# One block for a three-stage graph kernel, with early node rows and late weights moved in the DMA queue

**Profile.** How to read it: one execution, slowest core, us unless ns; L and a number is a source line. 1 busy time by engine, 2 the same in 40 slices (tenths; PEclk the granted TensorE clock), 3 DMA queues, 4 the chain that set the end, 5 groups by cost and what they waited for, 6 DMA issues and landing times. The chain is left out here.

```text
span 2607.9 us, 54153 instructions
## 1 busy us (share of the span) xinstructions
PE 2501.4 (96%) x14435; PEld 2143.1 (82%) x14435; DVE 2336.2 (90%) x4740; ACT 1842.0 (71%) x3546; POOL 1874.8 (72%) x1613
## 2 busy tenths in 40 slices
PE   6887599999999999999999999999999899999999
PEld 5666488888888888888888888888887688888888
DVE  6877599999999999999999999999998588888888
ACT  3444488888888888888898988989897333333332
POOL 6777599999999999999999999999999100000000
PEclk9999799999999999999999999999999899999999
DMA  7995334343333434343433334343432799999996
GB/s 272 354 353 208 134 122 160 140 159 147 149 149 148 158 142 155 145 160 138 159 147 151 147 149 156 144 154 145 161 134 91 271 377 377 381 375 377 376 382 257
DMA packets 152447, 541.28 MB, mean 208 GB/s; under 512 B 18710, under 2 KB 20104, under 8 KB 152398
## 3 DMA queue, kind: packets, MB, share of 16 engines
q1 hardware_dynamic: 141480, 515.50, 51.9%
q0 software_dynamic: 9504, 24.39, 3.0%
q10 hardware_dynamic: 1414, 0.83, 0.1%
HBM read 272.53 MB, written 269.70 MB: 208 GB/s over the span
## 5 line engine op out<-in xcount | busy, mean ns | idle before, releaser
L1285 PE MATMUL banks<-MLH,wTH 128*128 128x512 f32 x1568 | 545.2, 393 | 3.2 <-DVE MLH L1337 3.2
L891 POOL TENSOR_TENSOR wL<-w,wH 128x1024 fp32r<-128x1024 f32 x196 | 471.4, 2405 | 2.8 <-ACT wH L1029 2.7
L1286 PE MATMUL banks<-MLH,wTL 128*128 128x256 f32 x1568 | 440.0, 281 | 0.0
L1364 ACT ACTIVATE wTH<-wTg 128x2048 fp32r<-128x2048 f32 x98 | 188.0, 1918 | 351.3 <-PE banks L1286 351.3
L906 POOL TENSOR_TENSOR w<-e,erec 128x1024 f32<-128x1024 f32 x196 | 374.4, 1910 | 0.3 <-DVE erec L986 0.3
L1285 PEld LDWEIGHTS banks<-MLH,wTH 128*128 128x128 f32 x1568 | 295.2, 188 | 68.7 <-ACT MLH L1382 3.5
L1079 PE MATMUL banks<-CL,yTH 128*128 128x512 f32 x784 | 326.2, 416 | 4.2 <-DVE yTL L991 4.1
L1097 PE MATMUL banks<-wL,yH 128*128 128x512 f32 (+1 forms) x784 | 326.3, 416 | 2.6 <-POOL wL L891 2.6
L1099 PE MATMUL banks<-wH,yL 128*128 128x512 f32 (+1 forms) x784 | 312.0, 398 | 0.0
L1080 PE MATMUL banks<-CH,yTL 128*128 128x512 f32 x784 | 310.0, 395 | 0.0
L1081 PE MATMUL banks<-CH,yTH 128*128 128x512 f32 x784 | 309.5, 395 | 0.0
(11 more groups left out here) (203 smaller groups left out, 6698.2 us busy)
## 6 DMA issues: line engine op xcount, KB each, us to landing
wT_s<-wT SPq DMA_DIRECT2D x196, 512.0 KB, 3.2
wTg<-wT_s SPq DMA_DIRECT2D x98, 1024.0 KB, 7.1
nbr<-fill SPq DMA_DIRECT2D x98, 512.0 KB
ns<-nbr SPq DMA_DIRECT2D x98, 512.0 KB, 4.9
x_s<-x SPq DMA_DIRECT2D x98, 512.0 KB, 2.7
x1g<-x_s SPq DMA_DIRECT2D x98, 512.0 KB, 9.0
xs<-in_x SPq DMA_DIRECT2D x97, 512.0 KB, 3.8
out_x<-res SPq DMA_DIRECT2D x97, 512.0 KB, 6.0
```

The costliest lines, as they stand in the source:

```text
L891: pool.tensor_tensor(wL[:, r2, :], w[:, r2, :], wH[:, r2, :].bitcast(F32), ALU.subtract).then_inc(wL_ready, 1)
L1285: pe.matmul(to[:, :], wTH[:, r, at], MLH[:, k, :], start=(k == 0), stop=False)
L1286: last = pe.matmul(to[:, D:2 * D], wTL[:, r, at], MLH[:, k, D:2 * D], start=False, stop=(k == HC - 1))
```

**Old kernel.**

| | value |
|---|---|
| median of 3 runs | 2610.11 us |
| the profiled execution, its own time | 2610.24 us |
| its span in the trace | 2607.9 us, 54153 instructions |
| TensorE matmul / weight load busy | 2501.4 us (96%) / 2143.1 us (82%) |
| VectorE busy | 2336.2 us (90%) |
| ScalarE busy | 1842.0 us (71%) |
| GpSimd busy | 1874.8 us (72%) |
| DMA | 541.28 MB, mean 208 GB/s |
| granted TensorE clock | 0.984 of full speed |

**Task.**

```python
# graph layer, on h = layernorm(x)
neigh_mean = segment_sum(h[src], dst) / maximum(deg, 1)
out = relu(concatenate([h, neigh_mean], -1) @ W + b)
x = x + out / maximum(norm(out), 1e-12)
# attention layer, on y = layernorm(x), 8 heads, 64 slices of width 64
w = softmax((y @ W_x + b_x) @ W_slice + b_slice) / temp)     # per node and head
slice_token = einsum('nc,ng->gc', y @ W_fx + b_fx, w) / (w.sum(nodes) + 1e-5)
q, k, v = slice_token @ W_q, slice_token @ W_k, slice_token @ W_v
out_slice = softmax(q @ k.T * SCALE) @ v
x = x + einsum('gc,ng->nc', out_slice, w) @ W_out + b_out
```

**Patch.** The three blocks become one; each engine runs the code of the three stages one after the other, and where a block's end held it back, it waits on a semaphore. The tiles of the first node rows (`xs`) and some that go with them are kept free of the edge stage's tiles, so that four groups of `x` are loaded at the end of the fills. The nine weight loads move from the tenth fill to behind the last. Node rows and neighbour rows have a semaphore each, and VectorE waits for the neighbour rows just ahead of the sum that uses them. The last split of weights on VectorE (`part_fx`) moves into the final steps of the edge loop. Several semaphores of the edge stage are merged.

```diff
 def run_steps(engine, items, lag, unroll, peel, step, between=()):
...
     for s in range(full * unroll, items + lag):
         step(s // unroll, s % unroll)
+        if s in between:
+            between[s]()
...
 (edge stage, SyncE)
-                run_steps(sp, GROUPS, 2, 2, 5, fill_step, {9: late_weights})
-                sp.wait_ge(late, 9 * 16)
+                run_steps(sp, GROUPS, 2, 2, 5, fill_step)
+                late_weights()
+                for g in range(4):
+                    sp.dma_start(flat(xs[:, g]), row(x_g, g)).then_inc(x_in[g], 16)
                 for i in range(RING):
-                    sp.wait_ge(scattered_rows[i], 16 * len(range(i, CHUNKS, RING)))
+                    sp.wait_ge(rows_done[i], 16 * len(range(i, CHUNKS, RING)))
...
 (edge stage, VectorE)
                 run_steps(v, CHUNKS, OUT_LAG, U, 1, edge_step, {4: part_centre, 12: part_w1, 14: part_scale,
-                                                                15: part_split})
-                part_fx()
+                                                                15: part_split, 100: part_fx})
...
 (pair stage, SyncE)
-                        else:
+                        elif not isinstance(g, int) or g >= 4:
                             sp.dma_start(flat(xs[:, r]), row(x_g, g)).then_inc(x_in[r], 16)
-                        sp.dma_start(flat(ns[:, r]), row(nbr_g, g)).then_inc(x_in[r], 16)
+                        sp.dma_start(flat(ns[:, r]), row(nbr_g, g)).then_inc(ns_in[r], 16)
...
 (pair stage, VectorE)
-                        v.wait_ge(x_in[gslot], turn * 32 + 32)
+                        v.wait_ge(x_in[gslot], turn * 16 + 16)
...
                         v.wait_ge(pow_ready, n + 1)
+                        v.wait_ge(ns_in[gslot], (turn + (j - 1) // 8) * 16 + 16)
                         v.wait_ge(z_done, n + 1)
...
 (pair stage, TensorE)
                 pe.wait_ge(ones_y, 6)
+                pe.wait_ge(c_read, 1)
                 for k in range(KC):
                     pe.matmul(bank[BS + k][:, :], zero_bf[:, 0:P], zero_bf[:, :], start=True, stop=False)
...
                         if isinstance(n, int) and n == 0:
+                            pe.wait_ge(weights_split, 1)
+                            pe.wait_ge(products_made, CHUNKS)
...
 (output stage; the same at the head of the other engines)
-            @block.vector
-            def _(v):
+            def on_vector(v):
+                v.wait_ge(sums_in, PAIRS)
+                v.wait_ge(wT_ready, 2 * PAIRS)
...
+        early = ctx.enter_context(ExitStack())
+        xs, bn, mv, squares, roots, xTH, xTL, z = early_tiles(early)
+        with ExitStack() as stage:
+            edge_sync, edge_scalar, edge_gpsimd, edge_vector, edge_tensor = edge_stage(stage)
+        with ExitStack() as stage:
+            pair_sync, pair_scalar, pair_gpsimd, pair_vector, pair_tensor = pair_stage(stage)
+        early.close()
+        out_sync, out_scalar, out_gpsimd, out_vector, out_tensor = output_stage(ctx)
+
+        block = ctx.enter_context(nc.Block())
+
+        @block.sync
+        def _(sp):
+            edge_sync(sp)
+            pair_sync(sp)
+            out_sync(sp)
```

More of the change, by code:

```diff
@@ L137, in build, with early_tiles, edge_stage @@
         minus_half = sb("minus_half", [P, 6])
-        with ExitStack() as stage:
+        x_in = [sem(f"x_in{i}") for i in range(4)]
+        rows_done = [sem(f"rows_scattered{i}") for i in range(RING)]
+        weights_split = sem("weights_split")
+        c_read = sem("c_banks_read")
+        late = sem("late_weights_in")
+        products_made = sem("products_ready")
+        sums_in = sem("token_sums_in")
+        wT_ready = sem("wT_ready")
+        wT_out = [sem(f"wT_out{i}") for i in range(4)]
+        def early_tiles(stage):
+            xs = sb("xs", [P, 4, TILES, D], stack=stage)
+            bn = sb("bn", [P, 2, 2, 2, 6], stack=stage)
+            mv = sb("mv", [P, 2, 2, 2, 2], stack=stage)
+            squares = sb("squares", [P, 2, 6], stack=stage)
+            roots = sb("roots", [P, 4, 6], stack=stage)
+            xTH = sb("xTH", [P, 2, 2 * D], F32R, stack=stage)
+            xTL = sb("xTL", [P, 2, 2 * D], F32R, stack=stage)
+            z = sb("z", [P, 2, 2 * D], stack=stage)
+            return xs, bn, mv, squares, roots, xTH, xTL, z
+        def edge_stage(stage):
             PIECE = SLOTS // 4
@@ L164, in build @@
             flag = sb("flag", [1, 1], I32, stack=stage)
[L165 to L171, removed]
             rank4 = sb("rank4", [P, 4], stack=stage)
@@ L192, in build @@
             key = sb("key", [P, RING], stack=stage)
+            xp = sb("xp", [P, 4, D + 2], stack=stage)
+            with ExitStack() as sort:
+                raw_i = sb("raw_i", [P, 2, SORT_CHUNKS], I32, stack=sort)
+                raw = sb("raw", [P, 2, SORT_CHUNKS], stack=sort)
+                all_i = sb("all_i", [P, PIECE], I32, stack=sort)
+                all_f = sb("all_f", [P, 4, PIECE], stack=sort)
+                place = sb("place", [P, PIECE], stack=sort)
+                before = sb("before", [P, PIECE], stack=sort)
+                edge_id = sb("edge_id", [P, 4, SORT_CHUNKS], stack=sort)
             xg = sb("xg", [P, RING, D], stack=stage)
@@ L199, in build @@
             e_term = sb("e_term", [P, RING], stack=stage)
-            xp = sb("xp", [P, 4, D + 2], stack=stage)
             equal = sb("equal", [P, 4, P], stack=stage)
@@ L226, in build @@
             chunks_scattered = sem("chunks_scattered")
-            again = sem("sorted_edges_in")
             order_done = sem("order_done")
[L229 to L235, removed]
+            edge_rows = sem("edge_rows")
+            rows_turned = sem("edge_rows_turned")
+            gnn_summed = sem("gnn_column_sums")
+            gnn_centred = sem("gnn_centred")
             wx_turned = sem("wx_turned")
@@ L249, in build @@
             gathered = [sem(f"rows_gathered{i}") for i in range(RING)]
-            scattered_rows = [sem(f"rows_scattered{i}") for i in range(RING)]
             e_stats = sem("edge_bn_stats")
@@ L262, in build @@
             count_ready = sem("r_count_ready")
-            product_ready = sem("products_ready")
             U = RING
-            block = stage.enter_context(nc.Block())
             def by_row(source, first, rows, width):
@@ L274, in build @@
             ROUNDS = 3
+            CLEARED, ALL_CLEARED = 7, 13
             ROOT_STEPS = 2 + 3 * ROUNDS
@@ L288, in four_at, with on_sync @@
                 return n, r, size
-            @block.sync
-            def _(sp):
+            def on_sync(sp):
                 last = CHUNKS - 1
@@ L317, in fill_step, with on_scalar @@
                         sp.dma_start(row(nbr_g, turn * 2 + j), flat(fill[:, :, :])).then_inc(written[j], 16)
-                run_steps(sp, GROUPS, 2, 2, 5, fill_step, {9: late_weights})
-                sp.wait_ge(late, 9 * 16)
+                run_steps(sp, GROUPS, 2, 2, 5, fill_step)
+                late_weights()
+                for g in range(4):
+                    sp.dma_start(flat(xs[:, g]), row(x_g, g)).then_inc(x_in[g], 16)
                 for i in range(RING):
-                    sp.wait_ge(scattered_rows[i], 16 * len(range(i, CHUNKS, RING)))
-            @block.scalar
-            def _(act):
+                    sp.wait_ge(rows_done[i], 16 * len(range(i, CHUNKS, RING)))
+            def on_scalar(act):
                 last = CHUNKS - 1
@@ L375, in _, with on_gpsimd @@
                 run_steps(act, CHUNKS, SUM_LAG, U, 1, step)
-            @block.gpsimd
-            def _(pool):
+            def on_gpsimd(pool):
                 pool.memset(dst_r[:, :], NO_NODE).then_inc(filled, 1)
                 pool.memset(src_r[:, :], 0).then_inc(filled, 1)
-                pool.memset(ws2[:, :, :], 0.0).then_inc(ws_cleared, 1)
+                pool.memset(ws2[:, :, :], 0.0).then_inc(consts, 1)
                 pool.memset(ident[:, :], 0.0).then_inc(consts, 1)
@@ L394, in _ @@
                                    base=0, pattern=[[0, 1]], channel_multiplier=1).then_inc(selected, 1)
-                pool.memset(ones_bf[:, :], 1.0)
                 pool.memset(minus_half[:, :], -0.5)
[L397 to L402, removed]
+                pool.memset(xp[:, :, D:D + 1], 1.0).then_inc(consts, 1)
+                pool.memset(xp[:, :, D + 1:D + 2], 0.0).then_inc(consts, 1)
+                pool.memset(src_i[:, CHUNKS:WIDTH], 0).then_inc(consts, 1)
+                pool.memset(tgt_i[:, CHUNKS:WIDTH], 0).then_inc(consts, 1)
+                pool.memset(need_i[:, CHUNKS:WIDTH], 1).then_inc(consts, 1)
+                pool.memset(keys[:, CHUNKS:WIDTH], 0.0).then_inc(consts, 1)
                 pool.wait_ge(flag_ready, 1)
@@ L422, in _ @@
                         pool.wait_ge(ranked, q + 1)
-                    pool.wait_ge(raw_in, 2 * 16)
+                    pool.wait_ge(kept, 5 * 16)
                     pool.memset(spare[:, 0:1], 0.0).then_inc(chunks_scattered, 1)
```

(136 more changed lines are left out.)

32 lines of the change are left out of this document (11 added, 21 removed).

**Predicted.** The prediction placed the gain in GpSimd's idle time in the edge stage and the turn to pairs, with the long pair and output stages outside: 4.1 + 6.4 + 1 = 11.5 us off 2610.1, or 2598.5 us, range 2592 to 2606.

**After the run.** About level: a run takes 0.42% less time than it did.

The changed kernel takes 2599.93 us (median of 6 runs, 2599.04 to 2601.47) against 2610.09 us before (6 runs, 2609.5 to 2615.16). The ratio is 0.9958, with a 95% interval of 0.9947 to 0.9968: 10.2 us less. The profiled execution took 2599.06 us, its span is 2596.6 us, 11.3 us shorter than the span before.

A forecast was written before the change was run, and what follows sets the result against it.

The forecast's parts named there:

- the weight loads: Edge stage: nine late weight loads delay the fills behind them, GpSimd idles ahead of three scatters; moving them saves 4.1 us.
- the turn: From edges to pairs: with node rows resident, the first z comes about 6.4 us earlier, near 283.6 instead of 290.13.
- the pair behind it: Start of the pair stage: the next pair, already turned, comes perhaps 1 us earlier still.
- The neighbour load: At the turn: still waits for scatters to land, issues 0.8 us earlier, at 279.5; adding its 4.2 us gives 283.7.
- The start of TensorE: At the turn: with node rows resident, at an estimated 278, two us after the last scatter's issue, for the memsets.
- its way to z: At the turn: TensorE needs the same 5.6 us from its start to the first z, about 283.6.
- The rival: Pair stage: VectorE's new wait for neighbour rows lengthens each of 196 pairs by 0.08 us, 2614 us; slower had 0.05.
- the third stage starts as before: Turn from the pair stage to the output stage: no change in its start, so no gain counted there.

**Why the prediction was right, and where a step of it failed.**

Forecast were 2598.5 us, faster, from three terms: 4.1 us for the weight loads, 6.4 us for the turn, 1 us for the pair behind it. Measured were 2599.93 us. The direction and the range held, and the two large terms came out at 4.16 and 6.80 us in the profile, but several steps to them were wrong, and part of the agreement is luck.

**The main cause is the turn from edges to pairs**: 6.8 of the 11.3 us between the two profiles. From the end of the last scatter's issue to the first z (VectorE's first sum with neighbour rows) it fell from 14.14 to 7.34 us, and it was 7.34 or 7.35 us in all four executions that were traced with the whole turn as changed, while the scatters before it ended anywhere from 271.83 to 292.80. With the single block and its semaphores alone it was 10.33 us, so this part gives 3.8 us: the first load goes out 2.5 us sooner, and TensorE starts 1.4 us sooner behind that load, as it no longer waits for neighbour rows. Node rows that are loaded before the scatters end give the other 3.0 us.

**The neighbour load was placed wrongly.** The forecast let this load go out only 0.8 us earlier than before, at 279.5 on the old time line, as it has to wait for the scatters to land; so its rows would have ended the first z at 283.7, at nearly the same time as TensorE's work. Measured, the load goes out 1.41 us after the scatter's issue instead of 4.34, 2.9 us earlier; z then waits for TensorE alone. Most of what had been put down to the scatters was the end of the block. The start of TensorE, forecast 2 us behind the scatter, came at 1.63, and its way to z, forecast 5.6, took 5.71. So the sum of the turn held because TensorE's own chain was right, and the step on the neighbour load, one of the two things that the term was built on, was 2 us off.

**The 1 us for the next pair was not there.** The forecast took the second pair's tile to be turned while the first waited for neighbour rows. As nothing waited for these rows, the second z follows the first by 5.26 us, before by 5.27.

**The weights' place: the mechanism was right, the sum of its gaps came out by luck, and the gain reached the end of the stage in only one of two traces.** The forecast put ScalarE's wait for the fill count down to the nine weight loads, and added up GpSimd's idle time ahead of three scatters (1.01, 2.60 and 1.40 us, less 0.30 each) to 4.1 us. The nine loads do hold up the fills: with them behind the tenth fill ScalarE's longest wait was 6.9 to 7.5 us in three kernels, with them behind the last it was at most 3.6 in four executions, and with twice the loads behind the tenth it was 15.8 and the scatters ended at 292.80. But the first of the three gaps is not theirs: it is 1.00 us in the changed kernel too, and 1.00 us with the loads put back. What went instead is a fourth gap, 1.12 us ahead of the scatter at 61.91, that the forecast left out. So 0.7 us were counted that stayed and 0.8 us were missed that went, and 4.1 met 4.16 by luck.

Moved alone in the kernel before, the loads gave 3.9 us by the ratio of the times (1.3 to 6.3). But the gain does not always arrive: in a second profile of the changed kernel itself the scatters ended at 276.12, as late as before (275.99), where TensorE at its lower clock held up the sums at the end of the edge stage; and with the loads put back into the changed kernel the time was 0.9962 of before, against 0.9958 and 0.9964 with them moved. How much this term gives inside the whole change stays open; in the two profiles of the changed kernel the scatters ended 4.16 us earlier than before and 0.13 us later.

**The rival did not come.** A new wait of VectorE for neighbour rows in each of 196 pairs, at 0.08 us each, would have cost 15.7 us. From the first z to the end it is 2317.43 us, before 2317.77, and 2316.3 to 2319.9 in the six traced executions with the new wait. That the third stage starts as before was right: from the start of TensorE's last sum of the pair stage to VectorE's first copy of the output stage it is 0.66 us, before 0.71.

**What to carry to other kernels.**

Leaving one block for the next can hold back the next block's first load: here it went out 3.94 us after the last scatter's issue, and 1.40 us in a single block, and then comes the load's whole way. Waiting on the semaphore that is really needed, with the next stage's first input already resident, took away half of a 14.1 us turn. Give inputs that are used at different times a semaphore each: TensorE started 1.4 us sooner behind the first load's issue once it no longer waited for rows that only VectorE needs. And look at the queue's own row for how long an issue takes before counting bytes: nine loads of 1344 KB in all kept a queue from its work for 11.8 us, 6.96 of them at the issue of a single row. At the 334 to 341 GB/s that the changed kernel moves from 30 to 60 us, these bytes are an estimated 4 us.

**What the hardware showed that was not expected.**

One kernel on one input differed by 4.3 us at the end of its first stage: in two executions of the changed kernel the scatters ended at 271.83 and 276.12. These are the windows of TensorE around that end (busy us and instructions, granted clock, DMA share, GB/s), first of the execution that ended earlier, then of the other:

```profile
253.00:257.00 4.00, 1.84 (x10) 1.00 0.29 92
257.00:261.00 4.00, 4.00 (x25) 1.00 0.24 85
```

```profile
254.00:258.00 4.00, 1.71 (x11) 1.00 0.29 99
258.00:262.00 4.00, 3.96 (x13) 0.57 0.25 87
```

Both times TensorE had been idle for over half of the 4 us ahead; once the clock then stayed at 1.00, once it was mostly at the lower of its two levels (1.2 instead of 2.4 GHz) and 13 matmuls took the time of 25. In the later execution the sums that GpSimd scatters were 2.8 us behind those of the earlier one ahead of this stretch (granted clock 0.81 and 0.85 from 235 to 245 us, 1.00 in the earlier) and 4.5 us behind in it. The Trainium skill, "TensorE: Matmul & The Clock Gate", Part 1, has TensorE's clock at 1.2 GHz by default and after idleness and at 2.4 GHz once it is busy, and says that the number of slow matmuls differs between runs of the same kernel. These traces agree: after much the same idleness the clock fell in one execution and not in the other.

The same is seen at the end of the pair stage. In the profiled run of the changed kernel GpSimd's last split came 14.35 us earlier than before (2013.20 instead of 2027.55), but TensorE's drain behind it, up to the start of its last sum, took 7.40 us instead of 5.15, at the lower clock, and the gain fell back to about 12 us. Of eight traced executions four took 5.14 or 5.15 us for this drain, with matmuls of 0.39 or 0.40 us at its end, and four 7.4 to 7.8, with 0.63 us. TensorE in the changed kernel's profile:

```profile
2015.00:2020.00 5.00, 5.00 (x15) 0.50 0.27 108
```

A single row of `b_fx`, 512 numbers into one partition, took SyncE 6.96 us to issue behind the tenth fill, and 4.56 us behind the last (6.09 to 7.16 and 4.56 to 6.15 us over the traced executions). No run here shows what it waits for. That it is a single row is not enough: 2 KB of `b_slice` into one partition took ScalarE's queue 0.73 us at the start of the kernel before. Directly ahead of `b_fx` stands a load of 127 rows (254 KB), and no run moved the one away from the other.
